# First stage of a four-stage, two-layer network on eight cores: entry in two halves, step sizes projected first, one table set by hand

## The chip, the cores and the metric

The kernel runs on all 8 cores of one Trainium2 chip, each core with its own share of the tokens and no exchange between cores. Each core has five engines with a queue of instructions each: PE (matrix products), DVE, ACT and POOL (elementwise work), SP (starts transfers). They meet only at semaphores. The metric is the device time of the slowest core in microseconds (us).

## What is computed

The reference applies four blocks to x (4 x 512 tokens of 256 features), each as x = x + layernorm(block(layernorm(x))). Only the first is touched in its arithmetic order:

```python
u_n = layer_norm(u, ln_w, ln_b)
proj = einsum('bsd,ed->bse', u_n, in_proj_w)      # z 512, x 512, B 128, C 128, dt 8
B, C = rms_norm(B, bnorm_w), rms_norm(C, cnorm_w)
dA = softplus(dt + dt_bias) * -exp(A_log)
y = ssd_chunked(x, dA, B, C, 64) + x * D          # decays exp(segsum(dA)), state per head
y = y * silu(z)
return u + einsum('bse,de->bsd', y, out_proj_w)
```

The second block is a routed mixture of 16 experts with sigmoid scores, the third a causal attention with squared products, the fourth eight experts with softmax scores kept up to a sum of 0.9 and silu gates.

## The kernel before

A core takes 512 tokens as four tiles of 128 (256 of its own and the 256 ahead of them, zeros on every second core). The four stages are blocks of code with a barrier of all engines between them; inside a stage `steps()` yields one order of steps, and each engine walks through it and does its own part of each step, so that the order on every queue is fixed by it. Products with fp32 accuracy are made in three passes (`three_pass`, L82 to L86): each operand is split in a rounded part `hi` (a cast, on ACT) and a rest `lo` (a subtraction, on DVE or POOL).

The first stage, `mamba` (L1508):

- SP starts two transfers of x, then the weights in four pieces; after the first piece come three small ones (`rows`: D, dt_bias, A_log; `cols`: norm weights; `carry`).
- DVE takes the statistics of the four tiles (L1864, L1868), POOL raises them to -0.5 (L1696), DVE makes the normalised `un` (L1876). PE runs 12 filler matmuls (`keep_clock`, L97), then turns `un` in two halves of the features, each over all four tiles (L2021). `uT`, `u_hi`, `u_lo` (L1801 to L1899) follow.
- POOL makes its constants (`le`, `gt`, `ones`, `later`, `resume`, `sel`, `sel_f`, L1697 to L1723) after its power. `sel` and `sel_f` have 128 rows, of which 16 are not zero.
- The weights are split in seven pieces of about 512 columns: `split_hi` on ACT (L1784), `split_lo` on DVE (L1882), all of DVE's being done by the time B and C are being projected.
- Step BCD (one per tile): B, C and the 8 columns of dt in one product of 264 columns. XP: x. DT: softplus by Abs, Exp, Ln on ACT and a chain of short operations on DVE (L1915 to L1933), `da` (L1935); POOL's power for B and C and its scaled identity `diag` (L1743). DA: `da` turned, `da_hi`, and on DVE the tiles `a` (L1942) and `das` (L1945); also the decays (L2046, L1831). BC: B and C turned. EL: eight matmuls with `sel` (L2059), eight scans on DVE (L1950), exp on ACT. POOL's `xdec` (L1755) waits for the decay. Then G, ET, ST, ZP (z, with silu), M, Y, V and the norms.

A PSUM bank is claimed in turn; PE waits for the bank's eighth predecessor to be read (`claim`). Table loads of ACT (`ACT_TABLE_LOAD`) are put in by the compiler: ahead of the first function that the loaded table lacks. In the second to fourth stage `prep.take_hi` (L239) casts the turned input on ACT first, `prep.take_lo` (L243) subtracts on DVE, and PE's first products wait for that.

## Time and profile before

| what | us |
|---|---|
| median of 3 runs | 278.77 (277.73 to 279.37) |
| span of the slowest core (6) in the profiled execution | 276.2 |
| spans of the other cores | 273.1 to 275.5 |
| first stage in that execution | about 0 to 82.7 |
| second, third, fourth | 82.7 to 142.8, to 193.8, to 276.2 |

The profiled execution has no time of its own outside the profile; its span runs from the first instruction of a core to its last, and a run's time has the start and end of the launch around it. In the profile, a row tells when a group of instructions started, how long it lasted in all, on which engine and line, what it wrote from what, and in brackets how long the engine had been idle before and what released it. PE is matrix work, PEld its weight loads.

### The profile page before, as it was taken

To read this page: it belongs to the slowest core of one execution; us is meant where nothing else is said; L and a number is where in the kernel's file an instruction comes from. 1 tells how busy PE (TensorE), PEld (TensorE's weight loads), DVE (VectorE), ACT (ScalarE), POOL (GpSimd) and SP (SyncE) were. 2 spreads that over 40 slices of the span, in tenths; PEclk is the share of its full clock that TensorE was granted. 3 is DMA by queue.
4 is the path that set the end of the run, shared out by engine and by line. 5 is a ranking of instruction groups with operands and counts; after the bars stand their busy time and mean duration, and the time that the engine had idled before them with its cause. 6 is when DMAs were issued, how large, how long until landed. Compare 5 with 4: busy or idle time off the path is not lost. (4 is left out here: it accounts for less than half of the span.)

```text
span 275.5 us, 4219 instructions; the slowest of 8 cores (273.1 to 276.2 us)
## 1 busy us (share of the span) xinstructions
PE 228.9 (83%) x1440; PEld 183.6 (67%) x1440; DVE 193.3 (70%) x365; ACT 160.9 (58%) x310; POOL 158.7 (58%) x181
## 2 busy tenths in 40 slices
PE   7329659996689499968989989998999979999971
PEld 7228535775566276745866854456899979999970
DVE  2685899799748969997845644347247967776763
ACT  1077745733535369969354788872786465567421
POOL 2933526868639828757779044567662726876302
PEclk9658995999889869999999999999999999999997
DMA  5698000000000000000009990000001564250001
GB/s 117 191 352 309 10 2 0 1 2 0 0 0 6 0 0 1 0 0 4 0 0 269 313 335 4 1 2 1 0 2 29 202 228 178 93 187 4 0 0 39
DMA packets 3621, 19.87 MB, mean 72 GB/s; under 512 B 1296, under 2 KB 1552, under 8 KB 2320
## 3 DMA queue, kind: packets, MB, share of 16 engines
q1 hardware_dynamic: 3600, 19.60, 21.5%
q8 instruction: 11, 0.18, 0.3%
q14 instruction: 10, 0.08, 0.1%
HBM read 19.34 MB, written 0.26 MB: 71 GB/s over the span
## 5 line engine op out<-in xcount | busy, mean ns | idle before, releaser
L86 PE MATMUL ffn_bank<-ffn_xT_hi,all_w_lo 128*128 128x256 f32 (+2 forms) x136 | 39.1, 288 | 0.0
L274 POOL TENSOR_TENSOR all_w_lo<-all_w,third_w_hi 128x512 fp32r<-128x512 f32 x16 | 22.8, 1459 | 14.8 <-ACT third_w_hi L270 14.8
L274 POOL TENSOR_TENSOR all_w_lo<-all_w,ffn_w_hi 128x512 fp32r<-128x512 f32 x16 | 22.1, 1409 | 13.0 <-ACT ffn_w_hi L270 13.0
L86 PEld LDWEIGHTS ffn_bank<-ffn_xT_hi,all_w_lo 128*128 128x128 f32 (+1 forms) x136 | 25.4, 187 | 0.5
L390 ACT ACTIVATE ffn_h_hi<-ffn_h 128x512 fp32r<-128x512 f32 x16 | 10.1, 633 | 26.7 <-DVE ffn_h L470 26.7
L1245 POOL TENSOR_TENSOR ffn_h_lo<-ffn_h,ffn_h_hi 128x512 fp32r<-128x512 f32 x14 | 19.2, 1375 | 8.0 <-ACT ffn_h_hi L1310 8.0
L842 POOL TENSOR_TENSOR attn_at<-attn_at,attn_tri 128x256 f32<-128x256 f32 (+1 forms) x12 | 10.9, 916 | 17.4 <-ACT attn_at L902 17.4
L84 PE MATMUL ffn_bank<-ffn_xT_hi,ffn_w_hi 128*128 128x256 f32 x64 | 18.4, 287 | 2.1 <-DVE ffn_h L470 2.1
L473 DVE TENSOR_TENSOR ffn_h_lo<-ffn_h,ffn_h_hi 128x512 fp32r<-128x512 f32 x16 | 11.1, 693 | 11.2 <-ACT ffn_h_hi L390 11.2
L84 PE MATMUL ffn_bank<-ffn_xT_hi,third_w_hi 128*128 128x256 f32 x64 | 18.2, 285 | 0.3 <-POOL all_w_lo L274 0.3
L1454 PE MATMUL ffn_bank<-ffn_xs,all_w_hi 128*128 128x512 f32 x32 | 14.2, 443 | 4.9 <-DVE ffn_square_up L1378 3.2
L85 PE MATMUL ffn_bank<-ffn_xT_lo,third_w_hi 128*128 128x256 f32 x64 | 18.0, 281 | 0.0
L85 PE MATMUL ffn_bank<-ffn_xT_lo,ffn_w_hi 128*128 128x256 f32 x64 | 18.0, 281 | 0.0
L85 PE MATMUL ffn_bank<-all_w_lo,ffn_h_hi 128*128 128x256 f32 x64 | 17.9, 280 | 0.0
L902 ACT ACTIVATE attn_at<-attn_bank 128x512 f32<-128x512 f32 x28 | 15.4, 602 | 3.3 <-PE attn_bank L1072 3.2
L84 PEld LDWEIGHTS ffn_bank<-ffn_xT_hi,ffn_w_hi 128*128 128x128 f32 x64 | 12.1, 188 | 2.5 <-issue 2.2
L1455 PE MATMUL ffn_bank<-ffn_xs,all_w_lo 128*128 128x512 f32 x32 | 13.6, 424 | 0.0
L470 DVE TENSOR_TENSOR ffn_h<-ffn_sg,ffn_bank 128x512 f32<-128x512 f32 x16 | 10.9, 680 | 3.7 <-ACT ffn_sg L385 3.6
L270 ACT ACTIVATE ffn_w_hi<-all_w 128x512 fp32r<-128x512 f32 x24 | 13.3, 619 | 0.0
L270 ACT ACTIVATE third_w_hi<-all_w 128x512 fp32r<-128x512 f32 x24 | 13.2, 617 | 0.0
L1296 ACT ACTIVATE ffn_relu<-ffn_bank 128x512 f32<-128x512 f32 x17 | 10.0, 588 | 5.3 <-PE ffn_bank L1455 3.9
L1385 DVE TENSOR_TENSOR ffn_h<-ffn_square_up,ffn_bank 128x512 f32<-128x512 f32 x16 | 11.0, 687 | 3.0 <-PE ffn_bank L1466 2.4
(384 smaller groups left out, 802.2 us busy)
## 6 DMA issues: line engine op xcount, KB each, us to landing
all_w<-w SPq DMA_DIRECT2D x8, 1536.0 KB, 8.7
all_w<-w SPq DMA_DIRECT2D x1, 3216.0 KB, 18.2
attn_staged<-w SPq DMA_DIRECT2D x3, 512.0 KB, 10.9
all_w<-w SPq DMA_DIRECT2D x1, 1024.0 KB, 20.1
all_x<-x SPq DMA_DIRECT2D x2, 256.0 KB, 3.1
attn_staged<-w SPq DMA_DIRECT2D x1, 264.0 KB, 5.3
out<-all_x SPq DMA_DIRECT2D x2, 128.0 KB, 2.0
attn_rows<-rows SPq DMA_DIRECT2D x1, 12.0 KB, 5.5
```

The lines of the kernel that those rows point to most:

```text
L84: pe.matmul(out, w_hi, x_hi, start=start, stop=False, skip_group_check=True)
L85: pe.matmul(out, w_hi, x_lo, start=False, stop=False, skip_group_check=True)
L86: return pe.matmul(out, w_lo, x_hi, start=False, stop=stop, skip_group_check=True)
L270: act.activation(self.hi[e % len(self.hi)][:, cols], self.staged[:, e % self.slots, cols], ACT.Copy).then_inc(done, 1)
L274: return eng.tensor_tensor(self.lo[:, at, cols], self.staged[:, at, cols], self.hi[e % len(self.hi)][:, cols], ALU.subtract)
L470: dve.tensor_tensor(h[:, n % 2, :, :], sg[:, n % 2, :, :], u_bank[mp][:, :].rearrange("p (m n) -> p m n", m=2), ALU.mult).then_inc(s_h, 1)
L473: dve.tensor_tensor(h_lo[:, e % 2, 2 * mp:2 * mp + 2, :], h[:, n % 2, :, :], h_hi[:, e % 2, 2 * mp:2 * mp + 2, :], ALU.subtract).then_inc( ...
L902: act.activation(out, src, ACT.Square, scale=D3 ** -0.5).then_inc(s_at, 1)
L1245: eng.tensor_tensor(out, h[:, n % 4, :], hi, ALU.subtract).then_inc(done, 1)
L1385: dve.tensor_tensor(h[:, n % 4, :], qu[:, n % 2, :], r_bank[n % 2][:, :], ALU.mult).then_inc(s_h, 1)
L1454: pe.matmul(bk[:, :], wcol(w_hi, "routed", 2 * (n - 1) + which), xs[:, :], start=True, stop=False)
L1455: ins = pe.matmul(bk[:, :], wcol(w_lo, "routed", 2 * (n - 1) + which), xs[:, :], start=False, stop=True)
```

## The change

- The small inputs `rows` and `cols` become the first 32 columns of the first weight transfer; `carry` comes after the weights.
- POOL makes all constants ahead of its first power. `sel` and `sel_f` have 16 rows now and are copied by ACT from a 16x8 `pick`; `diag` is made by ACT, head by head, four ahead of the entry and four in step BC.
- The entry is done in two halves of two tiles each: statistics, power, turning, `u_hi` (now straight from PSUM on ACT), `uT` (DVE) and `u_lo`. PE has 14 filler matmuls ahead and 3 after each half.
- A step DTP projects the 8 columns of dt for two tiles; the order is DTP 0, two tiles of B and C, DTP 1, DT, two tiles of B and C, NORM, two tiles of x, DA, two tiles of x, DECAY, BC. DVE's splits of the weights are placed: piece 0 in the entry, 1 after the addition for dt, 2 after `da`, 3 to 6 in DECAY, ahead of `a`.
- Tables are loaded by hand (`use_tables`): one with ln and exp at the start, silu at ZP, sigmoid, sqrt and silu as the first instruction of ACT in the second, third and fourth stage, and ln/exp and silu around the router's exp in the fourth. The small Sqrt that the third stage ran early is gone.

```diff
+LN_EXP, SIGMOID, SQRT, SILU = 6, 2, 3, 18
+def use_tables(act, which):
+    act.add_instruction(mybir.InstLoadActFuncSet(name=act.bass.get_next_instruction_name(), act_func_set_id=which))
...
+                use_tables(act, SILU)
                 act.wait_ge(weights.router_landed, 16)
...
+                        use_tables(act, LN_EXP)
                         act.wait_ge(s_ms, 1)
                         act.activation(p[:, :, :], p[:, :, :], ACT.Exp).then_inc(s_exp, 1)
+                        use_tables(act, SILU)
...
+                use_tables(act, SQRT)
...
-                        act.activation(warm[:, :], eps[:, :], ACT.Sqrt)
...
+                use_tables(act, SIGMOID)
                 for k in range(KH):
                     prep.take_hi(act, k, turned[k])
...
             yield "A1", 0
-            for t in range(NT):
+            yield "DTP", 0
+            for t in range(2):
                 yield "BCD", t
-            yield "XP", 0
-            yield "DT", 0
+            yield "DTP", 1
+            yield "DT", 0
+            for t in range(2, NT):
+                yield "BCD", t
+            yield "NORM", 0
...
+                use_tables(act, LN_EXP)
+                act.wait_ge(sems["const"], 1)
+                for out, width in ((sel, P), (sel_f, D1)):
+                    act.activation(out[:, :, :], pick[:, :].unsqueeze(2).broadcast_to([2 * H1, H1, width]), ACT.Copy)\
+                       .then_inc(sems["sel"], 1)
+                split_hi(range(1))
...
+                            act.activation(u_hi[:, k, part(n)], bank_of("u", n, k)[:, part(0)], ACT.Identity,
...
-                        split_lo(range(FIRST - 1, len(PIECES)))
...
+                        split_lo(range(1, 2))
...
+                        split_lo(range(2, FIRST))
+                    if what == "DECAY":
+                        split_lo(range(FIRST, len(PIECES)))
+                        dve.wait_ge(sems["rstd"], HALVES + 1)
...
-                        keep_clock(pe, bank[7][:, 0:P], ident[:, :], 12)
+                        keep_clock(pe, bank[7][:, 0:P], ident[:, :], 14)
...
+                            keep_clock(pe, bank[7][:, 0:P], ident[:, :], 3)
+                    if what == "DTP":
+                        pe.wait_ge(sems["w_lo"], 1)
+                        pe.wait_ge(sems["u_lo"], (t + 1) * KH)
```

On DVE, from the entry's last operations to the scans of step EL, before (`attn_el` are the scans, `attn_xs` the copies of x):

```order
L1899 TENSOR_TENSOR attn_u_lo<-attn_uT,attn_u_hi 128x512 x2
L1882 TENSOR_TENSOR attn_w_lo<-attn_staged,attn_w_hi 128x512 x5
L1907 TENSOR_TENSOR attn_dt<-attn_bank,attn_rows 128x8 x4
L1904 COPY attn_xs<-attn_bank 128x512
...
L1935 SCALAR_TENSOR_TENSOR attn_da<-attn_dts,attn_rows 128x4x8 x2
L1904 COPY attn_xs<-attn_bank 128x512 x3
L1942 TENSOR_SCALAR attn_a<-all_x,attn_moments,attn_rstd 128x256 x4
L1945 SCALAR_TENSOR_TENSOR attn_das<-attn_da_hi,attn_keep_da,attn_bank 16x512
L1950 SCALAR_TENSOR_TENSOR attn_el<-attn_bank,attn_later 128x512 x8
```

The same place on DVE in the changed kernel:

```order
L1944 TENSOR_TENSOR attn_dt<-attn_bank,attn_staged 128x32
L1918 TENSOR_TENSOR attn_w_lo<-attn_staged,attn_w_hi 128x512
...
L1972 SCALAR_TENSOR_TENSOR attn_da<-attn_dts,attn_staged 128x4x8 x2
L1918 TENSOR_TENSOR attn_w_lo<-attn_staged,attn_w_hi 128x512
L1941 COPY attn_xs<-attn_bank 128x512 x2
L1985 SCALAR_TENSOR_TENSOR attn_das<-attn_da_hi,attn_keep_da,attn_bank 16x512
L1941 COPY attn_xs<-attn_bank 128x512 x2
L1918 TENSOR_TENSOR attn_w_lo<-attn_staged,attn_w_hi 128x512 x4
L1981 TENSOR_SCALAR attn_a<-all_x,attn_moments,attn_rstd 128x256 x4
L1990 SCALAR_TENSOR_TENSOR attn_el<-attn_bank,attn_later 128x512 x8
```

Four of the splits moved from ahead of the step sizes to between the last copy of x and the tiles `a`, and `das` moved ahead of the last two copies.

On ACT, at the head of the second stage, before (`ffn_xT_hi` is the cast of the turned input):

```order
L1282 UNCONDITIONAL_BRANCH [waits barrier_Pool_Activation_PE_DVE_SP_release]
L239 ACTIVATE ffn_xT_hi<-ffn_bank 128x512 [waits attn0_out_moments_done] x2
L1287 ACT_TABLE_LOAD
L1287 ACTIVATE ffn_probT<-ffn_bank 16x512 [waits attn0_uT]
L1289 ACTIVATE ffn_x_hi<-ffn_bank 128x512 [waits attn0_u_hi]
```

And there in the changed kernel:

```order
L1292 UNCONDITIONAL_BRANCH [waits barrier_Pool_Activation_PE_DVE_SP_release]
L104 ACT_TABLE_LOAD
L246 ACTIVATE ffn_xT_hi<-ffn_bank 128x512 [waits attn0_out_moments_done] x2
L1298 ACTIVATE ffn_probT<-ffn_bank 16x512 [waits attn0_un]
L1300 ACTIVATE ffn_x_hi<-ffn_bank 128x512 [waits attn0_uT]
```

The load moved from behind the two casts to ahead of them, directly behind the barrier.

## Rows read from the trace of the kernel before

**Rows 1.** Spans of the cores: span, mean granted clock of PE.

```profile
core 6: 276.2 us, clock 0.932
```

**Rows 2.** Timeline of core 6, entry: start, length, engine, line, operation.

```profile
1.61 5.30 PE L97 MATMUL attn_bank<-all_ident 128*128 128x128 f32 x24 [1.61 <-POOL all_ident L1692]
...
7.06 0.64 ACT L1784 ACTIVATE attn_w_hi<-attn_staged 128x528 fp32r<-128x528 f32 x1 [4.98 <-DMA attn_staged<-w]
...
7.95 3.77 DVE L1876 TENSOR_SCALAR attn_un<-all_x,attn_moments,attn_rstd 128x256 f32<-128x256 f32 x4 [1.08 <-POOL attn_rstd L1696]
...
18.57 0.56 PE L84 MATMUL attn_bank<-attn_w_hi,attn_u_hi 128*128 128x264 f32 x1 [5.46 <-DVE attn_u_lo L1899]
```

**Rows 3.** Windows: length, busy PE, PEld, DVE, ACT, POOL, PEclk, DMA, GB/s.

```profile
32.00:34.00 2.00, 0.22 (x1) 0.25 (x2) 1.63 (x5) 1.85 (x4) 0.95 (x2) 0.97 0.01 4
34.00:36.00 2.00, 2.00 (x6) 1.54 (x6) 1.53 (x2) 0.27 (x1) 2.00 (x3) 0.50 0.03 8
36.00:38.00 2.00, 1.89 (x9) 1.41 (x7) 2.00 (x3) 1.03 (x3) 0.45 (x1) 0.67 0.00 0
```

**Rows 4.** Timeline, PE: first and last of the 24 projections of x.

```profile
23.84 0.39 PE L84 MATMUL attn_bank<-attn_w_hi,attn_u_hi 128*128 128x512 f32 x1
...
29.21 0.39 PE L86 MATMUL attn_bank<-attn_w_hi,attn_u_lo 128*128 128x512 f32 x1
```

**Rows 5.** Timeline: weight splits, step sizes, decays, and what precedes the scans.

```profile
18.34 3.09 DVE L1882 TENSOR_TENSOR attn_w_lo<-attn_staged,attn_w_hi 128x512 fp32r<-128x512 f32 x5
...
24.84 0.17 DVE L1907 TENSOR_TENSOR attn_dt<-attn_bank,attn_rows 128x8 f32<-128x8 f32 x1 [0.98 <-ACT attn_junk L1813]
...
27.66 0.19 DVE L1933 SCALAR_TENSOR_TENSOR attn_dts<-attn_dt,attn_dts 128x32 f32<-128x32 f32 x1
...
27.89 2.00 DVE L1935 SCALAR_TENSOR_TENSOR attn_da<-attn_dts,attn_rows 128x32 f32<-128x32 f32 x2
...
29.82 1.87 DVE L1904 COPY attn_xs<-attn_bank 128x512 f32<-128x512 f32 x3
...
30.47 0.31 PE L2046 MATMUL attn_bank<-attn_da,attn_ones 128*128 128x32 f32 x2
30.62 0.39 PE L2046 MATMUL attn_bank<-attn_da,attn_gt 128*128 128x32 f32 x2
...
31.61 1.36 DVE L1942 TENSOR_SCALAR attn_a<-all_x,attn_moments,attn_rstd 128x256 f32<-128x256 f32 x4
...
33.40 3.04 POOL L1755 TENSOR_TENSOR attn_xdec<-attn_xs,attn_decay 128x512 f32<-128x512 f32 x3
...
34.47 9.02 DVE L1950 TENSOR_TENSOR_SCAN attn_el<-attn_bank,attn_later 128x512 f32<-128x512 f32 x8 [0.84 <-PE attn_bank L2059]
```

**Rows 6.** Timeline, second stage: a weight split on DVE beside a select on POOL.

```profile
85.88 2.62 DVE L1328 TENSOR_TENSOR all_w_lo<-all_w,all_w_hi 128x512 fp32r<-128x512 f32 x1
85.95 2.00 POOL L1266 TENSOR_SCALAR_AFFINE_SELECT ffn_sel<-ffn_sel 128x2048 fp32r<-128x2048 f32 x1
```

**Rows 7.** Timeline, heads of the second, third and fourth stage.

```profile
82.76 1.07 PE L234 MATMUL ffn_bank<-all_ident,all_xn 128*128 128x128 f32 x8 [1.25 <-PEq L64]
...
83.43 1.09 ACT L239 ACTIVATE ffn_xT_hi<-ffn_bank 128x512 fp32r<-128x512 f32 x2 [3.43 <-PE ffn_bank L234]
...
84.53 1.28 ACT L1287 ACT_TABLE_LOAD   x1
...
143.51 1.09 ACT L239 ACTIVATE attn_xT_hi<-attn_bank 128x512 fp32r<-128x512 f32 x2 [2.14 <-PE attn_bank L234]
...
193.80 0.22 ACT L375 ACTIVATE ffn_rw_hi<-third_router 128x16 fp32r<-128x16 f32 x1 [0.94 <-PEq L804]
...
194.27 0.66 ACT L239 ACTIVATE ffn_xT_hi<-ffn_bank 128x256 fp32r<-128x256 f32 x2 [0.25 <-PE ffn_bank L234]
```

**Rows 8.** Chain of work that ended last, at 201: start, length, what.

```profile
200.99 0.13 PE ffn_bank L86
201.12 0.02 issue
201.14 0.70 DVE ffn_h L470
```

More of the change, by code:

```diff
@@ L1501, with mamba @@
 BCD = 2 * STATE + H1
-WB, WX, WZ, WOUT = 0, KH * BCD, KH * (BCD + INNER), KH * (BCD + 2 * INNER)
+ROWS, COLS, WB = 0, 3 * H1, 32
+WX, WZ, WOUT = (WB + KH * (BCD + n * INNER) for n in range(3))
 W1 = WOUT + KI * HID
 STATE_DECAY, KEY_DECAY = 0, 1
-def mamba(nc, x, x_dram, ident, half, carry, carry_dram, after, w_dram, rows_dram, cols_dram, w2, w2_hi,
+def mamba(nc, x, x_dram, ident, half, carry, carry_dram, after, w_dram, w2, w2_hi,
           w2_lo, down, w2_landed, prefetch):
@@ L1628, in mamba @@
                 "ZP": [(("z", t), "zs", t + 1)],
-                "DA": [(("daT",), "das", 1), (("decay",), "decay", 1)],
+                "DA": [(("daT",), "das", 1)],
+                "DECAY": [(("decay",), "decay", 1)],
                 "BC": [(("bT",), "bT", 1), (("cT",), "cT", 1)],
@@ L1734, in _ @@
                 for what, t in steps():
[L1735 removed]
+                    if what == "NORM":
                         pool.wait_ge(sems["bc_sum"], 2 * NT)
@@ new lines, in _ @@
+                        for n in range(HALVES):
+                            for k in range(KH):
+                                dve.wait_ge(sems["u_hi"], n * KH + k + 1)
+                                dve.tensor_scalar(uT[:, k, part(n)], bank_of("u", n, k)[:, part(0)], cols[:, 2 + k:3 + k],
+                                                  cols[:, 2 + KH + k:3 + KH + k], ALU.mult, ALU.add)\
+                                   .then_inc(sems["uT"], 1)
+                            if n == 0:
+                                split_lo(range(1))
+                            for k in range(KH):
+                                dve.wait_ge(sems["uT"], n * KH + k + 1)
+                                dve.tensor_tensor(u_lo[:, k, part(n)], uT[:, k, part(n)], u_hi[:, k, part(n)],
+                                                  ALU.subtract).then_inc(sems["u_lo"], 1)
@@ new lines, in _ @@
+                    if what == "DTP":
+                        out = claim(pe, "dtp") if t == 0 else bank_of("dtp")
+                        pe.wait_ge(sems["w_lo"], 1)
+                        pe.wait_ge(sems["u_lo"], (t + 1) * KH)
+                        for t_ in range(t * INB, (t + 1) * INB):
+                            for k in range(KH):
+                                wd = slice(WB + (k + 1) * BCD - H1, WB + (k + 1) * BCD)
+                                ut = slice(t_ * P, (t_ + 1) * P)
+                                ins = three_pass(pe, out[:, t_ * H1:(t_ + 1) * H1], u_hi[:, k, ut], u_lo[:, k, ut],
+                                                 w_hi[:, wd], w_lo[:, wd], k == 0, k == KH - 1)
+                        ins.then_inc(sems["dtp_full"], 1)
```

250 lines of the change are left out of this document (128 added, 122 removed).

## The prediction

> **What bounds the kernel now.** I read the spans of the cores first: core 6 is the slowest, 276.2 us [rows 1]. All rows are of this one execution; it has no time of its own beside the three runs, whose median, 278.77 us, lies 2.6 us above that span, so I sum on the span and add the difference to the median. Then I read the timeline of the first stage (0 to 82 us) engine by engine. The change is there, except for four table loads in later stages.
>
> Entry: PE spends 5.30 us on filler from 1.61, the first weights are split from 7.06, the four normalised tiles take DVE 3.77 us from 7.95, and the first projection runs at 18.57, after 5.46 us of idle [rows 2]. The three-pass projections of x run back to back at full clock, (29.21 - 23.84) / 23 = 0.233 us each over 24 matmuls [rows 4]. Meanwhile the step sizes go from their first operation at 24.84 to the last one before da at 27.66; da takes 2.00 us for two operations that work on 32 elements [rows 5]. What ends the first half of the stage is DVE: the last three copies of x (1.87), the four tiles a (1.36), das, and then eight scans from 34.47 to 43.49 that go one behind the other [rows 5]. The order behind them is the same in both kernels, so **the start of the first scan, 34.47, is the mark**: what it moves, the end of the stage moves.
>
> **The change, part by part.** All times are us of that execution.
>
> 1. Entry. PE now has 14 + 3 + 3 filler matmuls around eight transposes: 5.30 / 12 = 0.44 each [rows 2], so 8.8 from 1.61, and eight transposes take 1.07 [rows 7]: PE is free at 11.5. The other way in goes over ACT and DVE: w_hi ends at 7.06 + 0.64 = 7.70 if its transfer lands as before [rows 2], then twelve operations of 128x128 or 128x256 in turn (four scaled identities, exp, two u_hi; two uT, the split of the first piece, two u_lo), by 0.3 to 0.4 some 4 us, so 11.7. I take 11.6. The normalised tiles no longer meet POOL's constants: 3.77 falls to the 1.36 of the like tiles a [rows 5], but PE's filler hides that.
>
> 2. Step sizes first. Twelve matmuls of 8 columns per half; the nearest row has two of 32 columns in 0.15 (30.47 to 30.62) and 0.31 to their end [rows 5], so between 0.07 and 0.16 each; I take 0.08, near the start-to-start value, 1.0 per half. B and C of two tiles are 12 matmuls of 256 columns, half of 0.233 each if PE is at full clock: 1.4. So the second half of the step sizes is out at 11.6 + 1.0 + 1.4 + 1.0 = 15.0.
>
> 3. Their chain. From 24.84 to 27.66 + 0.19 it took 3.0, with one copy of 0.69 in it, whose place a weight split takes; table loads of ln and of exp (1.28 each) leave ACT, but DVE's row of operations was nearly gapless there, so the first gives this chain nothing. da loses its collision with POOL's scaled identity, 2.00 to about 0.4. Then DVE splits the third weight piece, 3.09 / 5, by its duration 0.69 [rows 5], and only then may x be projected: **PE waits for DVE's chain**. 15.0 + 0.1 + 3.0 + 0.4 + 0.7 = 19.2, against 23.84 before: 4.6 ahead. What is queued behind this wait on PE is all of x, B, C and the state work. PE has had B and C of tiles 2 and 3 until 16.4 and then idles 2.8.
>
> 4. The clock. After a stretch of 2 us with PE busy 0.22 the granted clock was 0.50, then 0.67 as a mean over the two microseconds after that [rows 3]: half speed (1.2 of 2.4 GHz) for 2 x (1 - 0.67) / 0.5 = 1.3 of these, 3.4 in all with the 2 before. It costs 1.7, half of it. A longer idle stands before x now, so I charge the same 1.7: two tiles of x take 2.8 + 1.7 = 4.5, to 23.7. The transposes of da between them 0.5, the other two tiles 2.8: 27.0. DVE's last copy of x ends at 27.8. Before it was 31.69: 3.9 ahead.
>
> 5. **DVE's tail.** Here the gain is spent. Four weight splits that stood beside B and C (from 18.34, hidden) now stand behind the last copy of x and ahead of the scans, 4 x 0.69 = 2.8, and a follows, 1.36. At just that moment ACT's decay releases POOL's three xdec, 3.04 in all [rows 5], which before ran beside das and the scans. What two such operations do to each other is seen in the second stage: a split of 0.69 took 2.62 because POOL's select of 2.00 ran [rows 6]; the one waited until the other was through. So the splits and xdec go in series: 27.8 + 2.8 + 3.0 + 1.4 = 35.0. If they did not hinder each other at all it would be 32.0. I take the full price, as both rows are of the same kind of operation. PE's part is ready by 29, so DVE ends it: das and its matmul (32.97 to 34.47, 1.5) no longer stand in line. The mark goes from 34.47 to 35.0, **+0.5**.
>
> The Trainium skill, "SBUF — State Buffer", in its overview of the memory, says that the two engines share a port pair, held for a whole instruction, when the DVE operation has two SBUF inputs and the GpSimd one reads SBUF, or when DVE is in a two-port mode. By that rule the splits and a are hit and the scans, which read PSUM, are not, and the mark is at 35.0. The trace agrees (2.62 for 0.69).
>
> 6. **Loads by hand at the heads of stages.** Every load stood behind the first casts, where ACT had time: in the second stage ACT waited 3.43 for PE, cast from 83.43 to 84.52, and loaded at 84.53, 1.28 [rows 7]. Now the load is the first instruction behind the barrier, which let PE go at 82.76: ACT is free at 84.04 in place of 83.43, and cast, split and the first matmul wait for it: +0.6. The third stage is built the same way (cast at 143.51, after a wait of 2.14 for PE): +0.6. In the fourth ACT was released at 193.80 and cast at 194.27 [rows 7]; now 193.80 + 1.28 + 0.2 = 195.28: +1.0. The load taken away there stood beside matmuls: the chain that ended last goes over PE until 200.99 and then to DVE, and does not pass that load [rows 8]. Sum +2.2. Around the router's exp the swap of load and two casts costs at most one split, 0.7, at least nothing; I take nothing. Below zero it cannot go, since no cast is released earlier.
>
> The same skill, "ScalarE: Activation LUTs", under what a table load costs, adds a drain of about 1.38 to each switch, 2.66 together. By that the three heads would cost 4.1 more, 285.6 in all. The trace speaks against it: cast end 84.52, load start 84.53.
>
> 7. Edits with one answer: constants and the two small inputs hidden in the entry (nothing from 5 to 12 us waits for them, cover 5 us and more); 16 rows in place of 128 as the weights of the scans' matmuls, nothing, since a matmul's time goes by its columns; the step sizes' own 24 x 8 columns leave B and C.
>
> Sum: +0.5 + 0.6 + 0.6 + 1.0 = **+2.7**: span 278.9, median 278.77 + 2.7 = **281.5 us**.
>
> **The rivals.** (a) PE keeps full clock through its wait for DVE, 1.7 less: 279.8. For it speaks that the idle comes after 5 us of dense work; against it that 2 us with 0.22 busy were enough at 32 to 34 [rows 3]. (b) The other side: full clock, and splits and xdec pass without a collision (POOL or ACT late, or small operations slip between): mark at 27.8 - 1.7 + 2.8 + 1.4 = 30.3, so -4.2 + 2.2 = -2.0, 276.8. It turns on whether xdec is released while the splits run, and on the clock. (c) The heads are covered by something that the rows don't show (another engine is late there anyway), so the loads cost nothing: +0.5, 279.3. Against it: DVE and PE start directly behind ACT's cast. (d) Slower still: the small matmuls don't hold the clock; step sizes and B and C run at half speed, +1.0 and +1.4: 283.9. (e) The change doesn't do what it says, with the step sizes out no sooner: needs the first w_hi late by 4 us; I give it no chance of its own.
>
> **How the numbers follow.** Forecast 0.45, (a) 0.20, (b) 0.10, (c) 0.12, (d) 0.13. A measurement of this kernel tells about 0.5%, 1.4 us, from no change. Faster by more: (b) and a little of (c), 0.12. Within: (a), (c) and the edge of the forecast, 0.33. Slower: 0.55. The range reaches from below (c), 278.2, to beyond (d), 284.2; (b) is left out.
>
> **What would show it.** First small matmul at 11.6, first matmul of x at 19.2 after some 2.8 us of idle with the clock at half behind it; splits of over 1.2 us each beside xdec; first scan at 35.0; the loads at 1.28 directly behind three barriers and the casts later by 0.6, 0.6 and 1.0. The forecast is wrong if the first scan is before 33 or if the later stages keep their length.

## The result and the profile after

| | before | after |
|---|---|---|
| median of the runs, us | 278.51 | 283.09 (282.31 to 283.91) |
| ratio after / before | | 1.017, 95% 1.015 to 1.020 |
| profiled execution, slowest core's span | 276.2 (core 6) | 280.9 (core 5), 282.63 in all |
| first scan, earliest and latest core | 31.48 and 34.47 | 32.41 and 38.24 |
| first scan, mean of eight cores | 32.8 | 35.7 |
| third stage, fourth stage with what follows (same on all cores within 0.4) | 50.95, 82.4 | 51.8, 82.5 |

The kernel is 1.7% slower. Times and ratios leave out executions in which the cores of one die took longer at a lower clock, or that took over 1.5% more than the fastest of the same kernel. Some names for what follows: the mark is the start of the first scan; the tail is VectorE's work from its last copy of x to the mark; the heads are the first operations of the second to fourth stage. PE is TensorE, DVE is VectorE, ACT is ScalarE, POOL is GpSimd.

On the slowest core the span grew by 4.7 us: 38.24 - 34.47 = 3.8 up to the first scan, nothing from there to the start of the third stage (108.4 us before, 108.3 now), 0.8 in the third, 0.2 in the fourth. The first stage by itself ended only 2.3 later (85.08 against 82.76), and the second took 1.4 longer (61.45 against 60.08). These two trade by core in both kernels: a core has a short stretch at half clock either late in the first stage (72 to 81) or in the second (117 to 128), and from the first scan to the third stage all cores need 107.8 to 108.5.

The direction and the range (278.2 to 284.2) of the forecast hold; its sum, +2.7, was two errors of opposite sign: the mark was put at +0.5 and moved by +3.8, the heads were put at +2.2 and cost +0.9. That the time fell inside the range is in part luck: the errors met.

First the spans, which answer to [rows 1]. Before, they lay between 273.1 and 276.2; now four (1, 2, 3, 6) are at 275.1 to 277.3 and three (0, 5, 7) at 280.3 or more:

```profile
core 0: 280.5 us, clock 0.915
core 1: 277.0 us, clock 0.943
core 2: 275.1 us, clock 0.949
...
core 5: 280.9 us, clock 0.915
```

The timeline of core 5, PE, in the entry [rows 2] (start, length, what, and in brackets the idle time and its releaser):

```profile
8.54 0.83 PE L97 MATMUL attn_bank<-all_ident 128*128 128x128 f32 x6
11.36 0.28 PE L84 MATMUL attn_bank<-attn_w_hi,attn_u_hi 128*128 128x8 f32 x1 [1.99 <-DVE attn_u_lo L1934]
...
16.62 0.35 PE L85 MATMUL attn_bank<-attn_w_lo,attn_u_hi 128*128 128x8 f32 x1
16.84 0.35 PE L86 MATMUL attn_bank<-attn_w_hi,attn_u_lo 128*128 128x8 f32 x1
...
22.65 0.79 PE L84 MATMUL attn_bank<-attn_w_hi,attn_u_hi 128*128 128x512 f32 x1 [0.77 <-DVE attn_w_lo L1918]
23.24 0.63 PE L85 MATMUL attn_bank<-attn_w_lo,attn_u_hi 128*128 128x512 f32 x1
```

The reader is to see three things. The filler ends at 9.37 and PE stands still for 1.99 us. Then matmuls of 8 columns start 0.22 us apart (16.62, 16.84). And x, which is [rows 4], starts at 22.65 rather than 19.2. In the windows (length, busy PE, PEld, DVE, ACT, POOL, PEclk, DMA share, GB/s) core 5 loses its clock at about 11.4 (0.86 as a mean over 10 to 12 is full clock for 1.44 of the 2 us), which is where the stop ends, and has it back only at about 28.5:

```profile
10.00:12.00 2.00, 0.64 (x4) 0.67 (x4) 2.00 (x5) 1.22 (x3) 0.00 (x0) 0.86 1.17 386
12.00:14.00 2.00, 2.00 (x11) 2.00 (x11) 0.93 (x5) 0.00 (x0) 0.00 (x0) 0.50 0.96 388
...
26.00:28.00 2.00, 2.00 (x7) 1.31 (x6) 0.31 (x1) 0.97 (x4) 0.00 (x0) 0.50 0.00 0
28.00:30.00 2.00, 2.00 (x11) 1.58 (x10) 1.22 (x2) 0.59 (x1) 0.00 (x0) 0.88 0.00 0
```

Core 2 of the same execution shows what the change gives where the clock holds:

```profile
12.00:14.00 2.00, 2.00 (x19) 2.00 (x19) 1.28 (x6) 0.00 (x0) 0.00 (x0) 1.00 0.84 296
...
18.00:20.00 2.00, 0.51 (x2) 0.47 (x3) 1.33 (x6) 1.97 (x7) 1.14 (x2) 1.00 1.04 343
```

Its first matmul of x, behind a stop of 2.02 us:

```profile
19.49 0.50 PE L84 MATMUL attn_bank<-attn_w_hi,attn_u_hi 128*128 128x512 f32 x1 [2.02 <-DVE attn_w_lo L1918]
```

There x starts at 19.49 (forecast: 19.2) and the first scan at 32.41. So the same program has its first scan anywhere from 32.4 to 38.2, by core, and the time of the kernel is the slowest core's. Before, B and C ran at half clock on all eight cores (windows from 16 to 20 read 0.50 everywhere), but the clock was back on each by 24, ahead of or within the first x tile, so the cores lay within 3 us.

The tail of core 5 [rows 5], on DVE and POOL:

```profile
31.64 0.69 DVE L1941 COPY attn_xs<-attn_bank 128x512 f32<-128x512 f32 x1 [0.71 <-PE attn_bank L86]
32.25 3.33 DVE L1918 TENSOR_TENSOR attn_w_lo<-attn_staged,attn_w_hi 128x512 fp32r<-128x512 f32 x4
35.50 2.82 DVE L1981 TENSOR_SCALAR attn_a<-all_x,attn_moments,attn_rstd 128x256 f32<-128x256 f32 x4
38.24 4.55 DVE L1990 TENSOR_TENSOR_SCAN attn_el<-attn_bank,attn_later 128x512 f32<-128x512 f32 x4
```

```profile
33.74 3.78 POOL L1772 TENSOR_TENSOR attn_xdec<-attn_xs,attn_decay 128x512 f32<-128x512 f32 x3
```

The splits take 3.33 and not 4 x 0.69, the tiles a 2.82 and not 1.36, xdec 3.78 and not 3.04: the collision is there, and it costs DVE 0.6 + 1.5, in all 2.0, not the 3.0 of the forecast. And the heads [rows 7], on ACT:

```profile
146.50 1.28 ACT L104 ACT_TABLE_LOAD   x1 [1.44 <-PEq L64]
147.79 1.09 ACT L246 ACTIVATE attn_xT_hi<-attn_bank 128x512 fp32r<-128x512 f32 x2
```

### The profile page after: what moved, and what is told of

It reads as the page before. It is cut to its first block and busy times, and to the rows that moved or that the text cites. A ratio compares the mean times of both kernels' runs of the same rounds, so it can differ in the third digit from the quotient of the medians.

```text
span 280.9 us, 4305 instructions; the slowest of 8 cores (275.1 to 280.9 us)
## 1 busy us (share of the span) xinstructions
PE 239.8 (85%) x1480; PEld 192.6 (69%) x1480; DVE 189.2 (67%) x368; ACT 161.9 (58%) x318; POOL 152.6 (54%) x177
## 5 line engine op out<-in xcount | busy, mean ns | idle before, releaser
L1255 POOL TENSOR_TENSOR ffn_h_lo<-ffn_h,ffn_h_hi 128x512 fp32r<-128x512 f32 x14 | 19.1, 1372 | 9.5 <-ACT ffn_h_hi L1321 9.5
L483 DVE TENSOR_TENSOR ffn_h_lo<-ffn_h,ffn_h_hi 128x512 fp32r<-128x512 f32 x16 | 11.8, 739 | 11.2 <-ACT ffn_h_hi L398 11.2
L1465 PE MATMUL ffn_bank<-ffn_xs,all_w_hi 128*128 128x512 f32 x32 | 14.9, 467 | 5.0 <-DVE ffn_square_up L1389 3.1
L85 PE MATMUL ffn_bank<-ffn_xT_lo,ffn_w_hi 128*128 128x256 f32 x64 | 17.9, 280 | 0.0
L85 PE MATMUL ffn_bank<-all_w_lo,ffn_h_hi 128*128 128x256 f32 x64 | 17.9, 280 | 0.0
L1466 PE MATMUL ffn_bank<-ffn_xs,all_w_lo 128*128 128x512 f32 x32 | 14.3, 445 | 0.0
L84 PEld LDWEIGHTS ffn_bank<-ffn_xT_hi,third_w_hi 128*128 128x128 f32 x64 | 12.0, 188 | 1.7 <-DVE ffn_xT_lo L250 1.1
L277 ACT ACTIVATE third_w_hi<-all_w 128x512 fp32r<-128x512 f32 x24 | 13.2, 617 | 0.0
```

What stands on the lines that cost most here:

```text
L84: pe.matmul(out, w_hi, x_hi, start=start, stop=False, skip_group_check=True)
L85: pe.matmul(out, w_hi, x_lo, start=False, stop=False, skip_group_check=True)
L277: act.activation(self.hi[e % len(self.hi)][:, cols], self.staged[:, e % self.slots, cols], ACT.Copy).then_inc(done, 1)
L483: dve.tensor_tensor(h_lo[:, e % 2, 2 * mp:2 * mp + 2, :], h[:, n % 2, :, :], h_hi[:, e % 2, 2 * mp:2 * mp + 2, :], ALU.subtract).then_inc( ...
L1255: eng.tensor_tensor(out, h[:, n % 4, :], hi, ALU.subtract).then_inc(done, 1)
L1465: pe.matmul(bk[:, :], wcol(w_hi, "routed", 2 * (n - 1) + which), xs[:, :], start=True, stop=False)
```

## The experiments

The theory after the result: TensorE's clock is lost between the filler and the x tiles, and this makes the mark late on the slowest core. The rivals: the collision on DVE's tail does it; or the spread has nothing to do with what TensorE runs. Each run was compared with the kernel before on the same chip (278.0, 278.15 and 277.93 us in the three groups; 278.51 for the changed kernel). So a difference of two times across groups is uncertain by about 0.6 us, and the ratios are the better guide. Granted clocks, windows and first scans are those of one profiled execution of each run. Diffs are against the changed kernel where nothing else is said.

**More filler ahead of the step sizes.**

```diff
-                            keep_clock(pe, bank[7][:, 0:P], ident[:, :], 3)
+                            keep_clock(pe, bank[7][:, 0:P], ident[:, :], 3 + 8 * n)
```

> Edit: the changed kernel with 8 more filler calls on TensorE after the second half's transposes (11 in place of 3; a call is two records at 0.14 us, so about 2.2 us), so that TensorE doesn't stand still from 9.4 to 11.4 us ahead of the first step-size matmul. Theory (the clock falls because of that gap, and the half clock on the step sizes, B, C and the first x tiles is what moved the first scan from 34.5 to 38.2 on the slowest core): most cores look like core 2 of the changed kernel, whose granted clock stayed at 1.00: first step-size matmul by 11.7, step-size matmuls 0.11 us apart in place of 0.21, first x matmul 19.5, first scan 32.4 to 33 on every core, total 4 to 5 us under the changed kernel, 278 to 279. Rival A (which core keeps its clock is settled by something else than this gap): the spread over cores stays, scans 32.4 to 38.2, total 282.5 to 283.5. Rival B (the delay is the collision of DVE and GpSimd at the tail): clock recovers but first scan stays over 36 on the slowest core.

Measured: 281.96 us (279.54 to 282.42), ratio 1.012 (1.008 to 1.016). First scans 38.09, 34.00, 32.86, 37.48, 36.48, 34.52, 33.88, 34.17 on cores 0 to 7. On cores 0, 3 and 4, where gaps of 0.7 to 1.0 us were still left between 10 and 14, the clock fell to 0.50 between 13.7 and 15.2; core 2 kept it with a gap like core 3's. Five held past 14, but four of these (1, 5, 6, 7) lost it between 19.7 and 20.8, at the end of their stop of 2.0 us ahead of x or up to 1.3 us behind it; only core 2 kept it throughout. So the latest core stayed where it was (38.09), and the forecast total was missed by 3 us: fewer cores were hit (four first scans over 36 in the changed kernel, three here), and the maximum hardly moved.

**No filler behind the halves.**

```diff
-                            keep_clock(pe, bank[7][:, 0:P], ident[:, :], 3)
```

> Edit: the changed kernel without the filler behind each half's transposes (3 calls each, 0.8 us in all). Theory (gap decides the clock): the gap ahead of the step sizes grows from 2.0 to about 2.4 us, so that no core keeps its clock; all eight show 0.50 for the step sizes, B and C, and first scans at 37.5 to 38.5 everywhere; since the total is that of the slowest core, which was there already, total 282.5 to 284. Rival A (cores differ by chance of another kind): still one to four cores with scans under 35. If the filler only delays: total lower by up to 0.8.

Measured: 283.20 us, ratio 1.019 (1.017 to 1.022); first scans from 34.79 to 38.64. The total is as expected; that all cores would be late was wrong (core 2 at 34.79, core 6 at 35.44). One core under 35 is the least that Rival A asked for. No core is early any more (32.41 in the changed kernel). The two filler runs say that the gap weighs, but it isn't the whole.

**Splits off the tail.**

```diff
-                        split_hi(range(1, FIRST))
+                        split_hi(range(1, len(PIECES)))
...
-                        split_lo(range(2, FIRST))
+                        split_lo(range(2, len(PIECES)))
...
-                        split_lo(range(FIRST, len(PIECES)))
```

(and ScalarE's `split_hi(range(FIRST, ...))` in "NORM" goes.)

> Edit: the changed kernel with the last four weight splits taken off the tail: ScalarE's four casts stand behind the first three (it idles 4.3 us there), VectorE's four subtracts stand behind the third split, where it waits 3.0 us for the first x tile. Theory (step 5 of the forecast: the four splits share a port with GpSimd's chunk-decay multiplies, 3.33 in place of 2.76 us, and hold back the copies of the layer-norm output and the scan): tail from the last x copy to the scan falls from 6.6 us by 3.3 (the splits) to about 3.2, or less if the scan then waits for TensorE or ScalarE (TensorE is through with its side at 34.9); first scan of the slowest core 38.2 to between 35.0 and 36.0, total lower by 2 to 3: 280 to 281. It doesn't touch the clock: cores still spread. Rival B (all of the delay is the clock): moved splits delay the x copies, and total is within 1 of the changed kernel.

Measured: 279.78 us (278.12 to 280.84), ratio 1.006 (1.004 to 1.009); 3.3 us under the changed kernel, or 2.8 if each is taken against the kernel before on its own chip, at the upper end of the 2 to 3 expected. The last copy of x on its slowest core, core 0, ends 0.4 later than on core 5 of the changed kernel (32.74, 32.33), and the scan starts 2.8 us earlier:

```profile
32.05 0.69 DVE L1940 COPY attn_xs<-attn_bank 128x512 f32<-128x512 f32 x1 [0.70 <-PE attn_bank L86]
32.66 2.86 DVE L1979 TENSOR_SCALAR attn_a<-all_x,attn_moments,attn_rstd 128x256 f32<-128x256 f32 x4
35.44 5.67 DVE L1988 TENSOR_TENSOR_SCAN attn_el<-attn_bank,attn_later 128x512 f32<-128x512 f32 x5
```

The tiles a still collide with xdec, 2.86 for 1.36. The clock can be taken out of the comparison: on the cores whose x tiles all ran at full clock, the first matmul of x and the first scan are 12.9 us apart in the changed kernel (cores 1, 2, 3, 4, 6) and 9.7 here (cores 2, 3, 4, 6). So placing the four splits on the tail cost 3.2 us, and the clock's spread is beside it: scans here still go from 30.48 to 35.44. Both causes are real and add.

**Loads back behind the casts.**

```diff
-                use_tables(act, SIGMOID)
                 for k in range(KH):
                     prep.take_hi(act, k, turned[k])
+                use_tables(act, SIGMOID)
```

(the same with SQRT in the third stage and SILU in the fourth.)

> Edit: the changed kernel with the three table loads by hand at the heads of stages 2, 3 and 4 put back behind the casts of the normalised input, where the kernel before had its loads. Theory (step 6 of the forecast, as measured: third stage 0.86 longer, fourth 0.15, second none): third stage shorter by 0.6 to 0.9, others within 0.2, total lower by 0.7 to 1.1, 282. Theory as forecast (0.6 + 0.6 + 1.0): total lower by 2.2. Rival (the third stage is longer since the stages' end moved for other reasons): within 0.3 of the changed kernel.

Measured: 281.9 us, ratio 1.013 (1.010 to 1.017), 1.2 less by the times and 0.7 when each is taken against the kernel before on its own chip; the total alone hardly tells it from the changed kernel's 1.015 to 1.020, but the lengths of the stages do. On every core the third stage is 51.3 (changed kernel 51.8) and the fourth 81.6 (82.5): the loads cost 0.5 and 0.9; in the second stage nothing is seen. The fourth is now 0.8 shorter than in the kernel before (82.4): the exchange of the load ahead of the router's exp gains 0.8, and had hidden nearly all that the load at the head cost. In the third, 0.3 us over the kernel before stay unexplained; they lie at its very end, where VectorE's last operation and TensorE's first of the fourth stage are 1.00 us apart (0.69 before).

**B and C first, then the step sizes.**

```diff
-            yield "DTP", 0
-            for t in range(2):
+            for t in range(NT):
                 yield "BCD", t
-            yield "DTP", 1
+            for n in range(HALVES):
+                yield "DTP", n
             yield "DT", 0
-            for t in range(2, NT):
-                yield "BCD", t
```

(and step BCD waits for the first weight piece and for its half's `u_lo`, as DTP does.)

> Edit: the changed kernel with the step sizes put behind B and C again (all four B/C tiles, then both halves' step sizes), nothing else; so TensorE's first work after its gap is 48 matmuls of 256 columns in a row, and the 24 of 8 columns come after them. Theory (the 8-column matmuls between the wide ones are work that doesn't bring the clock back; in the kernel before, every core's clock came back 4.3 to 4.5 us after its first B/C matmul and stood at 1.00 for all x tiles): clock back at 16 to 17 on every core, no core at half clock in the x tiles, first scan 34 to 35.5 on all eight, slowest core 2.5 to 3.5 earlier than the changed kernel, total 279.5 to 281. Rival A (order doesn't matter, the gap alone decides): cores spread 32.4 to 38.5 as before, total 282.5 or, with the step sizes up to 2.9 later, 284 to 286. Rival B (the tail decides): clock comes back and total is within 0.5 of the changed kernel.

Measured: 283.89 us, ratio 1.020 (1.017 to 1.022), first scans 35.94 to 39.41. The expected total was missed by 3 us. The total is close to Rival A's 284, but its mechanism isn't what happened: the clock did come back (or was held) during B and C, as the theory said, and fell again. (In the kernel before the clock came back 4.3 to 6.2 us after the first matmul of B and C, not 4.3 to 4.5 on every core.) Core 4, windows:

```profile
16.00:18.00 2.00, 2.00 (x20) 2.00 (x19) 0.00 (x0) 0.73 (x4) 1.01 (x2) 0.97 0.98 334
18.00:20.00 2.00, 0.53 (x3) 0.43 (x3) 1.37 (x6) 0.93 (x4) 2.00 (x2) 0.50 0.95 304
20.00:22.00 2.00, 0.00 (x0) 0.00 (x0) 1.86 (x9) 2.00 (x6) 0.22 (x1) 0.50 0.96 356
22.00:24.00 2.00, 1.93 (x5) 1.54 (x6) 0.01 (x1) 1.89 (x8) 0.00 (x0) 0.50 0.86 334
```

TensorE stops for 3.55 us ahead of x, since VectorE's last x-weight split stands behind the step-size chain, and x then runs at 0.50 on all cores for some 3 to 6 us. So there is a second place at which the clock is lost. The stop isn't its only cause: the mean of 0.97 over 16 to 18 puts the fall on core 4 at 17.9, and the stop begins at 18.52. What ran there were the 24 matmuls of 8 columns, first and last:

```profile
15.55 0.17 PE L84 MATMUL attn_bank<-attn_w_hi,attn_u_hi 128*128 128x8 f32 x1
18.17 0.35 PE L86 MATMUL attn_bank<-attn_w_hi,attn_u_lo 128*128 128x8 f32 x1
```

On cores 1, 3, 4 and 5 the clock fell ahead of the stop, while this row ran; on the other four 0.1 to 0.9 us into the stop.

**Filler at three places.** 14 calls behind the second half; in the step sizes and ahead of x:

```diff
+                            keep_clock(pe, bank[7][:, 0:TOK // HALVES], u_hi[:, 0, part(0)], 2)
...
+                        if t == 0:
+                            keep_clock(pe, out, u_hi[:, 0, :], 6)
```

> Edit: the changed kernel with filler at three places of TensorE: 14 calls in place of 3 behind the second half (about 3 us more, to 12.4, so that no core stands still ahead of the step sizes), two 256-column calls behind every tile of step sizes (0.9 us in all at full clock), and six 512-column calls ahead of the first x tile (1.3 us at full clock). After e_fill (8 calls: five of eight cores kept the clock past 14, cores 0, 3 and 4 with 0.6 us or more of idle time or a fall at 14 didn't) the theory is that gap and 8-column matmuls together cost the clock: granted clock 1.00 from 8 to 28 on all cores, first scans 32.5 to 34.5 on every core (fillers cost 1 to 1.5 where the clock had held anyway), total 279 to 280. Rival A (8-column work is harmless, idle alone counts): the same clock, not told apart here, but by the run with B and C first. Rival B (nothing on TensorE changes it): some core still at 0.50 from 14 to 20 and scan over 37, total 283 or more, since the fillers then run at half clock too (4 us more).

Measured: 280.65 us (278.64 to 282.39), ratio 1.009 (1.005 to 1.012). Six cores have 1.00 in every window from 8 to 28, and first scans from 33.00 to 34.08; cores 2 and 6 fell to 0.50 at about 15 and scan at 35.91 and 36.08. They had gaps of 1.2 and 0.5 us left between 10 and 14; but cores 3 and 7 kept the clock with 0.8 and 0.5, so the length of the gap alone doesn't settle it, and the expected 32.5 to 34.5 on every core was missed on two. The first row is the windows of core 0, the second that of the same time on core 5 of the changed kernel:

```profile
14.00:16.00 2.00, 2.00 (x20) 2.00 (x19) 0.00 (x0) 0.86 (x5) 0.00 (x0) 1.00 1.09 386
```

```profile
14.00:16.00 2.00, 2.00 (x10) 2.00 (x11) 0.00 (x0) 0.45 (x3) 0.00 (x0) 0.50 0.98 373
```

With nothing else changed but filler, about 2 us are back. The clock on TensorE was a cause of the delay.

**The kernel before with hand-set tables alone.** The exp+ln set at its start, the others at their old places, the exchange ahead of the router's exp:

```diff
+                use_tables(act, LN_EXP)
                 split_hi(range(FIRST))
```

> Edit: the kernel before with hand-set tables alone: the exp+ln set at the start, the silu set at the first gate, sigmoid, sqrt and silu of stages 2 to 4 where the automatic loads stood (behind the casts), the exp+ln set ahead of the wait in stage 4. Nothing else of the change. Theory: ScalarE's two loads of 1.28 us between step sizes and scan are gone (1.28 in the chain abs, exp, ln; 1.28 ahead of the decay's exp, of which part lay beside VectorE's x copies): first scan earlier by 1.3 to 2.0; fourth stage 0.8 shorter (81.6, as in e_heads); total 275.5 to 276.5, ratio 0.990 to 0.995. Rival (the loads were hidden beside VectorE's tail): 277.5 to 278.5.

Measured: 277.92 us (275.27 to 279.01), ratio 0.998 (0.994 to 1.001): no difference that can be told. Six of eight cores did as expected (first scans 29.91 to 32.29; core 5 went from 32.12 to 30.59), and the fourth stage is 81.6. Cores 0 and 7 scan at 36.85 and 35.15, later than any core before. Counted from the first matmul of x, which leaves out when a core came to it, the first scan follows after 10.4 to 10.7 us in the kernel before, after 9.1 on these six cores and after 13.1 to 13.2 on cores 0 and 7. Core 0, DVE and then POOL:

```profile
31.61 3.64 DVE L1956 TENSOR_SCALAR attn_a<-all_x,attn_moments,attn_rstd 128x256 f32<-128x256 f32 x4
35.17 0.73 DVE L1959 SCALAR_TENSOR_TENSOR attn_das<-attn_da_hi,attn_keep_da,attn_bank 16x512 fp32r<-16x512 f32 x1
36.85 2.34 DVE L1964 TENSOR_TENSOR_SCAN attn_el<-attn_bank,attn_later 128x512 f32<-128x512 f32 x2 [0.95 <-PE attn_bank L2073]
```

```profile
31.97 3.14 POOL L1766 TENSOR_TENSOR attn_xdec<-attn_xs,attn_decay 128x512 f32<-128x512 f32 x3
```

The tiles a took 1.38 on core 1, where xdec began after a's last tile was nearly through, and 3.64 here. The load that is gone had kept xdec (33.40 in [rows 5]) out of a's way; without it xdec is released earlier and on some cores lands on a. Which cores is settled one step ahead, by da and GpSimd's scaled identity. Core 0, then core 1:

```profile
27.87 2.02 DVE L1949 SCALAR_TENSOR_TENSOR attn_da<-attn_dts,attn_rows 128x32 f32<-128x32 f32 x2
```

```profile
25.23 0.30 DVE L1949 SCALAR_TENSOR_TENSOR attn_da<-attn_dts,attn_rows 128x32 f32<-128x32 f32 x2
```

On the six cores da starts 0.14 to 0.23 us ahead of the scaled identity and takes 0.3, where it took 1.9 to 2.0 on every core before. That saving of 1.6 to 1.7 is enough for their 1.5 us; the chain from the last addition for dt to da is hardly shorter (2.9 to 3.0 us, before 3.0 to 3.3), though a load of 1.28 is gone. On cores 0 and 7 da starts 0.03 to 0.05 us behind it and takes 2.0, as before. Counted from the first matmul of x, the tiles a then come 1.5 us later than on core 1 and xdec only 0.6, so that the two meet. A wait that was removed turned into a collision, and the slowest core decides.

**Everything together**: filler at three places, splits off the tail, loads behind the casts.

> Edit: the changed kernel with the fillers of e_hold, the four splits off the tail (e_splits) and the loads of stages 2 to 4 behind the casts (e_heads). Theory: the three prices add: 283.1 - 3.3 (splits, as measured) - 1.2 to 1.4 (heads) - 3 (clock) = 275.4 or so; splits and clock may overlap, so 274.5 to 277. Rival (fillers cost what the clock gives): 278.5.

Measured: 275.70 us (274.51 to 277.98), ratio 0.993 (0.990 to 0.995), as expected: the three prices add. In the profiled execution (274.51) the first scans are at 30.06 to 30.76 on all eight cores, the clock at 1.00 in every window from 8 to 30 on each. It isn't so in every execution: in four of eleven, at 277.5 to 278.0, one to three cores took 275.6 to 276.2 us at a mean clock of 0.929 to 0.942, and no trace of these shows where it was lost.

**x weights split early.**

```diff
+                        split_lo(range(1, FIRST))
                     if what == "XP":
...
-                        split_lo(range(1, 2))
...
-                        split_lo(range(2, FIRST))
```

> Edit: the changed kernel with VectorE's two subtracts for the x weights moved from the step-size chain (one in it, one behind it) to the end of the entry, where VectorE stands idle for 3.8 to 6.2 us; so the x tiles no longer wait for the step sizes, and TensorE goes from the last B/C tile into x without a stop. B with C first showed the clock falling a second time in just that stop (granted 1.00 at 16 to 18, TensorE idle 2.5 to 4 us, 0.50 for the x tiles until 27). Theory (the stop ahead of the x tiles costs the clock there): wide matmuls run unbroken from the second half's B/C tiles on, the clock is back by about 24 in the x tiles even where it was lost at 14, x tiles start 0.8 (half-clock cores) to 2.6 (full-clock cores) earlier, first scan 30 to 35.5, slowest core 2.5 to 3.5 earlier than 38.2, total 279.5 to 281. Rival (the x tiles' clock is decided by the first gap at 9.4 to 11.4 alone): slowest core only 0.8 earlier, 282 or more.

Measured: 281.56 us (280.78 to 282.82), ratio 1.013 (1.010 to 1.017); 1.5 less than the changed kernel by the times, about 1 when each is taken against the kernel before on its own chip, and short of what was expected. No core stops ahead of x any more, but the worst first scan is 36.95 in place of 38.24: 1.3 earlier, which is nearer to the rival's 0.8 than to the theory's 2.5 to 3.5. On core 5 TensorE was busy in all windows from 12 on, and the clock came back at 22 to 24; on cores 0 and 7 at 24 to 26. That is late for work without a stop, and points at the step sizes between B and C.

**The same, with B and C first.**

> Edit: the run with B and C ahead of the step sizes (e_bcfirst), with the same two subtracts moved to the end of the entry, so that the stop of 2.5 to 4 us ahead of its x tiles is gone. Theory: the clock comes back at 15 to 19 during B and C as it did there, and is now kept: 1.00 in all x tiles, on all cores; x starts right behind the step sizes at 17.5 to 20.5; first scans 33 to 34.5, total 279 to 280.5, 3.5 to 4.5 under e_bcfirst's 283.9. Rival (the 8-column matmuls themselves let the clock fall, with no stop): clock falls after the step sizes also here, and the total is 281.5 or more.

Measured: 279.94 us (279.76 to 280.09), ratio 1.006 (1.004 to 1.009), 4 us under the run with B and C first alone; first scans 32.04 to 35.64. The total is the theory's, the mechanism is the rival's. Core 0, windows:

```profile
16.00:18.00 2.00, 2.00 (x17) 2.00 (x16) 0.00 (x0) 1.44 (x8) 0.02 (x1) 0.80 0.97 334
18.00:20.00 2.00, 2.00 (x17) 1.95 (x18) 0.19 (x1) 0.08 (x1) 1.92 (x3) 1.00 0.86 291
20.00:22.00 2.00, 2.00 (x7) 1.54 (x6) 1.41 (x8) 1.72 (x6) 0.97 (x1) 0.55 1.06 351
22.00:24.00 2.00, 2.00 (x7) 1.46 (x6) 1.09 (x4) 2.00 (x7) 0.00 (x0) 0.59 0.83 318
```

and its PE timeline, where a stop would be written in brackets:

```profile
16.80 0.29 PE L86 MATMUL attn_bank<-attn_w_hi,attn_u_lo 128*128 128x256 f32 x1
16.92 0.17 PE L84 MATMUL attn_bank<-attn_w_hi,attn_u_hi 128*128 128x8 f32 x1
...
19.41 0.25 PE L86 MATMUL attn_bank<-attn_w_hi,attn_u_lo 128*128 128x8 f32 x1
19.52 0.48 PE L84 MATMUL attn_bank<-attn_w_hi,attn_u_hi 128*128 128x512 f32 x1
...
20.36 0.63 PE L84 MATMUL attn_bank<-attn_w_hi,attn_u_hi 128*128 128x512 f32 x1
20.78 0.63 PE L85 MATMUL attn_bank<-attn_w_lo,attn_u_hi 128*128 128x512 f32 x1
```

PE is busy without a stop, 24 matmuls of 8 columns run from 16.92 to 19.52, and behind them the clock falls: x starts 0.23 apart and from 20.36 on 0.42 apart. Five of the eight cores (0, 1, 2, 5, 6) show it, with PE at 2.00 in these windows; cores 4 and 7 lose it in the same place, 0.2 and 1.2 us into x. Core 3 ran the same row, from 16.46 to 19.06, and kept its clock. So **busy time with matmuls of 8 columns didn't hold the clock on seven of eight cores**, which is what rival (d) of the forecast says; what spared the eighth isn't shown.

**The best version**: everything together, the first four weight splits behind the entry and no filler ahead of x, which waits for nothing.

```diff
+                        split_lo(range(1, FIRST + 2))
...
-                        if t == 0:
-                            keep_clock(pe, out, u_hi[:, 0, :], 6)
```

(The removed lines are those of the run with everything together.)

> Edit: e_all (fillers ahead of and between the step sizes, splits off the tail, table loads behind the casts) with the x weights' two subtracts and those of the gate's two at the end of the entry, the last two behind the step sizes, and no filler ahead of the x tiles, which now wait for nothing. Theory: x tiles start at 17 to 17.5 in place of 20.6 to 21.1; the scan then waits for the step-size chain (da at about 19.3 against 19.6 in e_all), its transposes behind the second x tile, and VectorE's work: 0.7 us of splits less behind the chain, total behind it 2 splits 1.4 + 4 copies 2.8 + 0.7 + layer-norm output 2.9: first scan at 27.5 to 28.5, 2 to 3 earlier than e_all (30.1 to 30.8), on all cores, total 273.5 to 274.5. Rival (what GpSimd or ScalarE owe the scan, or the clock falling where TensorE now waits for the scan longer, takes the gain back): within 1 of e_all, 276.

Measured: 272.81, 272.96 and 273.15 us, ratio 0.981 (0.978 to 0.984): 5 us under the kernel before and 10 under the changed one. Two more executions took 277.75 and 277.78, the time of the kernel before: in these one or two cores took 275.8 to 276.0 us at a mean clock of 0.929, the others 269.1 to 272.0 at 0.946 or more. So the gain of 5 us is that of an execution in which all eight cores keep the clock, and the filler doesn't yet secure it. In the profiled one (272.81) first scans are at 28.30 to 29.24 on all cores, clock 1.00 from 8 to 28. Core 5, DVE:

```profile
26.38 1.27 DVE L1941 COPY attn_xs<-attn_bank 128x512 f32<-128x512 f32 x2
27.58 1.36 DVE L1979 TENSOR_SCALAR attn_a<-all_x,attn_moments,attn_rstd 128x256 f32<-128x256 f32 x4
28.87 9.00 DVE L1988 TENSOR_TENSOR_SCAN attn_el<-attn_bank,attn_later 128x512 f32<-128x512 f32 x8
```

The first scans are up to 0.7 us later than expected, and the total is still below the expected 273.5 to 274.5; what gave the rest isn't known. The scan no longer waits for splits or clock, but das is out only at 26.4: VectorE waited 2.98 us for ScalarE's cast of da, and ScalarE had stood 2.91 us, until 23.09, for GpSimd's power for B and C. The tiles a take 1.36 beside xdec here, and it is one xdec that grows, 2.26 for 1.04: which of the two pays differs from run to run.

## Why the forecast held in direction and missed in its parts

Rows of after are core 5's.

1. Entry: forecast 11.6, measured 11.36 there and 11.71 on core 2. Right. That PE would be free at 11.5 was wrong: it was free at 9.37, since the filler's price, 5.30 / 12 = 0.44 a call [rows 2], was that of a slow stretch; on core 5 the later calls took 0.28. Both stretches read 1.00 in PEclk, so that this column alone did not warn; that the slow one ran at half clock is likely by its pace, and not shown. This made the gap of 2 us that the sum doesn't have.
2. Step sizes and B/C: forecast out at 15.0, measured 19.1. **This is the step that failed.** The price of 0.08 for a matmul of 8 columns was too low on any clock: 0.11 at full, 0.21 at half. And 1.4 for two B/C tiles assumed full clock; seven of eight cores ran part of this at 0.50. It cost 4.1. Core 2, at full clock, needed 4.2 from its first small matmul to the end of the second half (11.71 to 15.94), core 5 7.7; the forecast had 3.4. So about 0.8 is the price of the matmul and 3.5 the clock.
3. The chain: from 19.1 to the first matmul of x at 22.65 is 3.5, forecast 4.2. The shape was right (PE waits for VectorE's split), the size 0.7 high: from the addition for dt to da it took 2.55 in place of 3.05, and da 0.29 where 0.4 was put. On core 5 PE stood only 0.77 for it, as B and C of the second half ended late.
4. The clock of x: charged 1.7, and 7.8 for the whole from first matmul to last. Measured 9.0 (22.65 to 31.6): half clock held from 22.65 to beyond 28 on the slowest core. That is 1.1 more. The size was near, the reason was not: the step let the stop ahead of x cost the clock. On core 5 it had been gone since 11.4 and never came back in between; on cores 1, 2, 4 and 6, which stopped 2.0 us there with the clock at 1.00, it stayed at 1.00 in all x tiles. (With more filler ahead it did fall there on four cores, so the stop isn't harmless either.)
   Together: 4.1 - 0.7 + 1.1 = 4.5, so the last copy of x ends at 32.3 and not 27.8.
5. DVE's tail: from there to the scan 7.2 was forecast, and 5.9 came. The collision is shown (three rows grow when they overlap) and moving the splits gave 3.2 back, but in series with xdec they were not: 2.0 of its 3.0 fell on VectorE. The Trainium skill, "SBUF — State Buffer", under the two separate sides of SBUF, says of the shared port pair that the side that comes second blocks entirely. The trace agrees in kind, not in the sum: between 33.74 and 38.24, 4.5 us, VectorE did some 2.7 of work and GpSimd 3.0. What ran beside what isn't resolved. 32.3 + 5.9 = 38.2. So the forecast was 4.5 too early up to the tail and 1.3 too dear in it.
6. The heads: the casts came later by 0.6, 0.6 and 0.9, as forecast (load 146.50 with the cast at 147.79, against [rows 7]). What failed is the rule that a late cast makes a late stage: the second stage took it up, the third lost 0.5 by the load, the fourth 0.9. "Below zero it cannot go" of the exchange at the router was wrong: it gained 0.8. The sum was 2.2 and the stages showed 0.9, again 1.3 too high. That +4.5 met two errors of -1.3 is luck; it is why the sum missed the change of the span by 2 us only (2.7, 4.7).
7. One-answer edits: nothing speaks against them.

Of the rivals, (d) had the mechanism, with 0.13 of the chance, and a price of 2.4 for it, where about 3.5 came; (a), full clock kept through the wait ahead of x, was true for four cores (1, 2, 4, 6), none of them the slowest; (b) was not seen, and (c) in the second stage alone. What the forecast lacked was the question of *which core*: it followed core 6, and took one path for eight. The rows of before held a warning: B and C ran at 0.50 on all eight cores there, and only [rows 3] were read for the clock.

Still open: why cores with the same gap keep or lose the clock (core 2 against core 5), beyond that their step sizes start up to 1.5 us apart; the 0.3 in the third stage; and whether the 8-column matmuls ahead of B and C or the gap weigh more in the changed kernel itself, since both were covered together in the run with three fillers. The windows of its cores give a hint: the first fall came in the stop or at its end on cores 4 and 5 (11.9, 11.4), during the first row of 8-column matmuls on cores 1 and 7 and at its end on core 6 (13.1 to 13.5), and during B and C behind it on cores 0 and 3 (14.4 to 14.5). So on the slowest core the gap did it.

## What to carry to other kernels

Ahead of every stretch of dense TensorE work ask what the engine did just before: a stop or a row of very narrow matmuls there can be paid in the stretch behind it, at up to twice the time. Where all cores must finish, work out the slowest core's path, not a typical one's: an edit that helps six cores and hurts two gives nothing. And when work is moved, or a wait in front of another engine is removed, look at what now runs beside it: here weight splits put on the tail cost 3.2 us, while VectorE stood idle for up to 6 us ahead of them.

## What the runs showed of the hardware

- Granted clock and busy share part ways: with PE busy 2.00 of 2.00 us, 24 matmuls of 8 columns 0.11 us apart were followed by 0.50 on seven of eight cores, x matmuls going from 0.23 to 0.42 us. The Trainium skill, "TensorE: Matmul & The Clock Gate", under what is actually happening, says that the gate goes by how busy the engine has been of late. The trace agrees only if busy isn't read as the profile's busy time.
- A matmul of 8 columns costs no less than its neighbours of 256: 0.11 to 0.12 us at full and 0.21 at half clock for either (cores 2 and 5 of the changed kernel); fewer columns saved nothing. The weight loads beside them were busy 2.00 of 2.00 us in the windows that hold such matmuls.
- Cores of one execution of one program differ by 5.8 us at the same mark (32.41 and 38.24), with the clock at 1.00 throughout on one and at 0.50 for 17 us on the other.
- In the kernel before with hand-set tables two cores lost 2.3 us to a collision (3.64 for 1.38 on the tiles a) that six cores missed, and 1.7 on da (2.0 for 0.3): a start of da 0.14 to 0.23 us ahead of GpSimd's operation missed it, and one of 0.05 us (core 6 of the kernel before) did not.
